# A fused three-block layer on one core: causal scores in 32-row tiles, and the bounded-score check three pairs earlier

## The edit

The causal attention now has four steps per half instead of eight. A step computes eight heads: two products, each of 32 rows of keys (four heads) with queries masked by the head's rank within the group of four, into two banks that lie side by side. One exponential and one causal mask then cover both banks. All four groups of a sequence share one masked query tile, made by VectorE alone in two operations of 128x512 per half; its buffer lies over the saved output of the cross attention, and the wait for the key copies goes to the point where half a's tokens are split for the experts. The check for bounded scores moves from pair 0 to pair 13 of the batch in front, the bound sum from pair 11 to pair 10, and the first two score tiles of batch 0 are issued ahead of their check. The lists of places follow.

```diff
-ST = HB * G
+ST = HB * G // 2
+        ranksel = place("ranksel", [P, GH])
-        starts = [region("khi"), region("kx", 1)]
-        qblk = place_half("qblk", [P, HB, H, T], starts)
-        starts = [region("qx"), starts[1]]
+        starts = [region("po_sb"), region("po_sb", 1)]
+        qblk = place_half("qblk", [P, HB, GH, T], starts)
+        starts = [region("qx"), region("kx", 1)]
-        PREPARE = (0, 1, 2, 3, 4, 5, 6, 7, 8, 9, 11)
+        PREPARE, CHECK = (0, 1, 2, 3, 4, 5, 6, 7, 8, 9, 10), 13
         TAIL_PE = [NT * 2 + m for m in (2, 5, 8, 14, 16, 25, 27, 29)] + [
-            NT * 3 + m for m in (0, *range(2, 10), 10, 11, 13, 14, 16, 20, 22, 23, 24, 25, 26, 28)]
+            NT * 3 + m for m in (0, 2, 4, 6, 8, 10, 12, 14, 16, 19, 21, 22, 23, 24, 26, 28)]
-        PLACES_PE = [0, 1.4, 2.4, 8, 9.6, 13.7, 17.2, 18.4, 21.5, *(24 + 1.2 * st for st in range(ST)), 34.5, 35.7, 37.5,
-                     39, 40.2, 43.8, 45, 45.9, 46.8, 47.7, 48.6, 50, 54.5, 56]
+        PLACES_PE = [0, 1.4, 2.4, 8, 9.6, 13.7, 17.2, 18.4, 21.5, *(23 + 2.2 * st for st in range(ST)), 33.2, 35,
+                     36.5, 37.7, 41.3, 42.5, 43.4, 44.3, 45.2, 46.1, 47.5, 52, 53.5]
...
# GpSimd, tail
-                pool.wait_ge(qk_saved[a], 2)
-                if a == 0:
-                    for g in range(G):
-                        pool.wait_ge(k_rep[g], K_REP * B)
-                for g in range(G):
-                    causal_q_group(pool, a, 1, g).then_inc(qblk_pool[a], 1)
-                    pool.wait_ge(qblk_pool[a], g + 1)
-                yield
...
# VectorE, tail
-                if a == 0:
-                    for g in range(G):
-                        dve.wait_ge(k_rep[g], K_REP * B)
+                for b in range(HB):
+                    dve.tensor_tensor(qblk[a][:, b, :, :], qT2[a][:, bass.ts(b, T)].unsqueeze(1).broadcast_to([P, GH, T]),
+                                      ranksel[:, :].unsqueeze(2).broadcast_to([P, GH, T]),
+                                      ALU.mult).then_inc(qblk_ready[a], 1)
                 dve.wait_ge(bound2_sums[a], 1)
...
-                for g in range(G):
-                    causal_q_group(dve, a, 0, g).then_inc(qblk_dve[a], 1)
...
                 dve.wait_ge(normed_saved[a], 4)
+                if a == 0:
+                    for g in range(G):
+                        dve.wait_ge(k_rep[g], K_REP * B)
...
# ScalarE, tail
-                    nc.scalar.activation(e2[a][b][:, GH * g:GH * g + GH, :].rearrange("p i q -> p (i q)"),
-                                         bank((BY, BZ)[st % 2]), ACT.Exp).then_inc(e2_exp[a], 1)
+                    nc.scalar.activation(e2[a][b][:, 2 * GH * pair:2 * GH * pair + 2 * GH, :].rearrange("p i q -> p (i q)"),
+                                         ps[:, BY:BY + 2, :].rearrange("p n q -> p (n q)"), ACT.Exp).then_inc(e2_exp[a], 1)
...
# TensorE, tail
-                    if st >= 2:
-                        pe.wait_ge(e2_exp[a], st - 1)
+                    else:
+                        pe.wait_ge(e2_exp[a], st)
...
+                    def causal(n, rows, start):
+                        return mm(bank(BY + n), kT2[a][rows, bass.ts(b, T)],
+                                  qblk[a][rows, b, :, :].rearrange("p i q -> p (i q)"), start=start, stop=True,
+                                  skip_group_check=True)
...
                     with pe.Else():
-                        mm(bank(out), keys, queries, start=True, stop=True).then_inc(s2_ready[a], 1)
+                        for n, rows in groups:
+                            last = causal(n, rows, True)
+                        last.then_inc(s2_ready[a], 1)
...
-                    if st == G:
+                    if st == 2:
                         pe.wait_ge(po2_saved[a], 1)
...
                 for st in range(ST):
                     causal_scores(st)
-                    if st >= 2:
-                        causal_values(st - 2)
+                    if st >= 1:
+                        causal_values(st - 1)
                     yield
...
# TensorE, cross attention
-            shift(0, 0)
             pe.wait_ge(v_ready, 2)
+            for m in range(2):
+                scores(0, 0, m, signal=scores_early)
+            shift(0, 0, 0)
...
-                    if j == 0 and b >= 1:
-                        shift(b, b % 2)
-                    scores(b, b % 2, 2 * j)
-                    scores(b, b % 2, 2 * j + 1)
+                    if (b, j) != (0, 0):
+                        scores(b, b % 2, 2 * j)
+                        scores(b, b % 2, 2 * j + 1)
...
+                    if b + 1 < B and j == CHECK:
+                        shift(b + 1, 1 - b % 2, NT * b + 2 * j + 2)
```

More of the change, by code:

```diff
@@ L144, in build @@
         fast2 = place("fast2", [P, 2], I32)
-        rmax2 = place("rmax2", [P, 2, GH])
+        rmax2 = place("rmax2", [P, 2 * GH])
         rsum = place("rsum", [P, B, H])
@@ L216, in build @@
         v_proj, v_ready = sem("v_proj"), sem("v_ready")
-        k_first = sem("k_first")
+        k_first, scores_early = sem("k_first"), sem("scores_early")
         k_rep = [sem(f"k_rep{g}") for g in range(G)]
@@ L235, in build @@
         qkv_out, qk_saved, v2_ready = sem2("qkv_out"), sem2("qk_saved"), sem2("v2_ready")
-        qblk_dve, qblk_pool = sem2("qblk_dve"), sem2("qblk_pool")
+        qblk_ready = sem2("qblk_ready")
         bound2_asked, bound2_sums, fast2_ready = sem2("bound2_asked"), sem2("bound2_sums"), sem2("fast2_ready")
@@ L268, in build @@
         HID_BANKS, OUT = (2, 3, 6, 7), 4
-        PREPARE = (0, 1, 2, 3, 4, 5, 6, 7, 8, 9, 11)
+        PREPARE, CHECK = (0, 1, 2, 3, 4, 5, 6, 7, 8, 9, 10), 13
         TAIL_PE = [NT * 2 + m for m in (2, 5, 8, 14, 16, 25, 27, 29)] + [
-            NT * 3 + m for m in (0, *range(2, 10), 10, 11, 13, 14, 16, 20, 22, 23, 24, 25, 26, 28)]
-        TAIL_ACT = [TAIL_PE[n] // 2 * 2 + 1 for n in (1, 4, 7, *range(9, 17), 20, 23, 24, 25, 26)]
-        PLACES_PE = [0, 1.4, 2.4, 8, 9.6, 13.7, 17.2, 18.4, 21.5, *(24 + 1.2 * st for st in range(ST)), 34.5, 35.7, 37.5,
-                     39, 40.2, 43.8, 45, 45.9, 46.8, 47.7, 48.6, 50, 54.5, 56]
[L280 to L285, removed]
+            NT * 3 + m for m in (0, 2, 4, 6, 8, 10, 12, 14, 16, 19, 21, 22, 23, 24, 26, 28)]
+        TAIL_ACT = [TAIL_PE[n] // 2 * 2 + 1 for n in (1, 4, 7, *range(9, 9 + ST), 10 + ST + 1, *range(13 + ST + 1, 17 + ST + 1))]
+        PLACES_PE = [0, 1.4, 2.4, 8, 9.6, 13.7, 17.2, 18.4, 21.5, *(23 + 2.2 * st for st in range(ST)), 33.2, 35,
+                     36.5, 37.7, 41.3, 42.5, 43.4, 44.3, 45.2, 46.1, 47.5, 52, 53.5]
+        PLACES_ACT = [1.9, 10.8, 19.7, *(24.2 + 2.2 * st for st in range(ST)), 36.9, 43.5, 44.5, 45.5, 46.5, 56.7]
+        PLACES_DVE = [0.7, 3.2, 5.3, 8.6, 12, 14.3, 16.4, 17.8, 20.5, 21.9, 29.5, 34.5, 35.5, 38.4, 40.1, 41.5, 44.1, 45, 45.9,
+                      46.8, 47.7, 49, 50.7, 52.5, 54, 54.4, 59.8]
+        PLACES_POOL = [5, 16, *(25 + 2.2 * st for st in range(ST)), 39.5, 50.5]
+        BESIDE_POOL = 2 + ST + 1
+        BESIDE_PE, SHIFT_DVE, SAVE_DVE, BESIDE_DVE = len(TAIL_PE), 7, 10, 23
         EXPERTS_A = [2.6, 3.3, 4, 4.7, 5.5, 6.4, 8.8, 11, 11.7, 12.4, 13.9, 14.6, 15.3, 17.3, 19, 19.8, 22, 22.8, 35.2, 36.2,
@@ L309, in score_buf @@
             return ps[:, 2 * (m % 2):2 * (m % 2) + 2, :]
[L311 to L316, removed]
         block = ctx.enter_context(nc.Block())
@@ L453, in tail @@
                 yield
-                pool.wait_ge(qk_saved[a], 2)
-                if a == 0:
-                    for g in range(G):
-                        pool.wait_ge(k_rep[g], K_REP * B)
-                for g in range(G):
-                    causal_q_group(pool, a, 1, g).then_inc(qblk_pool[a], 1)
-                    pool.wait_ge(qblk_pool[a], g + 1)
-                yield
                 for st in range(ST):
-                    b, g = st // G, st % G
+                    b, pair = st // 2, st % 2
                     pool.wait_ge(e2_exp[a], st + 1)
-                    e2_of = e2[a][b][:, GH * g:GH * g + GH, :]
+                    e2_of = e2[a][b][:, 2 * GH * pair:2 * GH * pair + 2 * GH, :]
                     pool.affine_select(out=e2_of, in_=e2_of, compare_op=ALU.is_ge, fill=0.0, base=0,
-                                       pattern=[[0, GH], [1, T]], channel_multiplier=-1).then_inc(e2_ready[a], 1)
+                                       pattern=[[0, 2 * GH], [1, T]], channel_multiplier=-1).then_inc(e2_ready[a], 1)
                     yield
@@ L606, in _ @@
             dve.memset(bqs[:, :, :], 0.0).then_inc(bq_cleared, 1)
-            dve.memset(ones2[0:1, :], 1.0)
+            dve.memset(ones2[:, :], 1.0)
             link(dve.memset(low_rows[:, :], 0.0))
@@ L621, in _ @@
             dve.wait_ge(consts_ready, 2)
+            link(dve.tensor_reduce(ranksel[:, :], headsel[:, :].rearrange("p (g i) -> p i g", g=G), AX.X, ALU.add))
             dve.wait_ge(in_bq, 12 * 16)
@@ L845, in causal_shifts @@
```

(88 more changed lines are left out.)

## What the kernel has to compute

```python
x = x + xattn(layernorm(x), ctx)          # 16 heads, 4 x 128 queries, 2048 keys, width 96 -> 128
h = layernorm(x)
h = h + min_gru(rmsnorm(h), Wg, bg, Wv, bv, Wd, bd)
q, k, v = split(rmsnorm(h) @ Wqkv.T)      # 16 heads of 8
scores = einsum('bhqd,bhkd->bhqk', q, k) / sqrt(8)   # causal within 128 tokens
h = h + (softmax(where(mask, scores, min)) @ v) @ Wo.T
h = h + glu_ffn(rmsnorm(h))
x = x + h
z = layernorm(x)
x = x + top2_of_8_experts(z)
```

## Baseline

| what | value |
|---|---|
| profiled execution, its own time | 316.3 us |
| its span | 314.6 us |
| mean granted clock of TensorE | 0.945 |
| TensorE matmul busy | 276.0 us (88%) |
| ScalarE busy | 170.7 us (54%) |
| VectorE busy | 138.6 us (44%) |
| GpSimd busy | 39.5 us (13%) |
| TensorE's share of the chain of waits | 71% |
| copy of one 128x512 bank by VectorE, line 738 | 0.688 us |
| granted clock, 172 to 196 us | 0.82 |
| granted clock, 196 to 314 us | 1.00 |

### Profiler output for the unedited kernel

One profiled execution on the slowest core, in us unless ns is written; L12 is line 12 of the kernel. 1 busy time (PEld: TensorE's weight loads), 2 busy tenths in 40 slices (PEclk: granted clock), 3 DMA queues, 4 the chain that ended last, 5 costly groups with the idle time before them and its releaser, 6 DMA issues.

```text
span 314.6 us, 8452 instructions
## 1 busy us (share of the span) xinstructions
PE 276.0 (88%) x3603; PEld 205.5 (65%) x3603; DVE 138.6 (44%) x352; ACT 170.7 (54%) x242; POOL 39.5 (13%) x60
## 2 busy tenths in 40 slices
PE   7968999959999979999862499999889899989995
PEld 2646875647865758866651144777688726988994
DVE  5672437204347007375510880234477732665121
ACT  1334667973678945767771075886445243324440
POOL 3500001000000000000000773000010552000000
PEclk9975999997999969999996599999999999999999
DMA  6389891888601988101999940000000000000000
GB/s 165 51 180 163 113 244 46 102 148 121 141 2 15 129 131 119 19 3 19 128 140 123 358 179 2 2 2 2 3 2 1 0 5 2 1 2 17 2 0 17
DMA packets 5682, 22.79 MB, mean 72 GB/s; under 512 B 2355, under 2 KB 2964, under 8 KB 3540
## 3 DMA queue, kind: packets, MB, share of 16 engines
q1 hardware_dynamic: 5542, 21.96, 37.8%
q10 hardware_dynamic: 96, 0.20, 0.3%
HBM read 9.17 MB, written 0.26 MB: 30 GB/s over the span
## 4 chain that ended last, share of the span: by engine, by line
PE 71%; SPq 7%; DVE 6%; issue 6%; ACT 5%; DMA 3%; POOL 0%; DVEq 0%; ACTq 0%
PE ps L1078 15%; PE ps L1064 12%; PE ps L1319 9%; SPq L325 7%; PE ps L1230 6%; PE ps L992 5%; ACT probs L503 5%; PE ps L999 4%; PE ps L1007 3%; PE ps L1266 2%; PE ps L1297 2%; DMA ctxT<-in_ctx 2%; PE ps L1299 2%; PE ps L1298 2%; PE ps L1241 2%
## 5 line engine op out<-in xcount | busy, mean ns | idle before, releaser
L503 ACT ACTIVATE probs<-ps 128x1024 f32<-128x1024 f32 x128 | 123.6, 1023 | 53.2 <-PE ps L1064 52.3
L1078 PE MATMUL ps<-probs,vx 128*9 128x128 f32 x2048 | 71.6, 280 | 3.0 <-issue 2.7
L1064 PE MATMUL ps<-qx,kx 49*128 49x256 f32 x512 | 53.6, 321 | 10.7 <-issue 5.5
L1078 PEld LDWEIGHTS ps<-probs,vx 128*9 128x9 f32 x2048 | 50.5, 92 | 14.1 <-issue 4.1
L1064 PEld LDWEIGHTS ps<-qx,kx 49*128 49x128 f32 x512 | 37.4, 195 | 32.7 <-issue 17.3
L558 ACT ACTIVATE hid<-ps 128x256 f32<-128x256 f32 x64 | 22.7, 383 | 20.6 <-PE ps L1299 20.6
L1319 PE MATMUL ps<-w,hid 128*128 128x128 f32 x256 | 32.2, 276 | 1.8 <-DVE y L944 1.7
L1319 PEld LDWEIGHTS ps<-w,hid 128*128 128x128 f32 x256 | 30.2, 192 | 2.5 <-issue 2.5
L444 POOL TENSOR_TENSOR rstd<-rstd,neg_half 128x2 f32<-128x2 f32 (+1 forms) x8 | 6.2, 776 | 162.7 <-DVE rstd L789 89.9
L1297 PE MATMUL ps<-tThi,w1hi 128*128 128x256 f32 x64 | 19.7, 308 | 1.0 <-ACT hid L558 0.4
L944 DVE SCALAR_TENSOR_TENSOR y<-ps,gates,y 128x128 f32<-128x128 f32 x32 | 9.7, 345 | 22.3 <-PE ps L1319 22.3
(11 more groups left out here) (207 smaller groups left out, 315.5 us busy)
## 6 DMA issues: line engine op xcount, KB each, us to landing
kx<-khi SPq DMA_DIRECT2D x60, 128.0 KB, 4.7
w<-in_w SPq DMA_DIRECT2D x2, 2048.0 KB, 12.2
kx<-klo SPq DMA_DIRECT2D x30, 128.0 KB, 4.4
ctxT<-in_ctx SPq DMA_DIRECT2D x4, 768.0 KB, 7.4
wa<-in_wa SPq DMA_DIRECT2D x1, 960.0 KB, 8.0
kx<-khi SPq DMA_DIRECT2D x6, 64.0 KB, 2.5
xb<-in_x SPq DMA_DIRECT2D x1, 256.0 KB, 2.7
wout<-in_wout SPq DMA_DIRECT2D x1, 256.0 KB, 7.8
```

The lines of the kernel that those rows point to most:

```text
L503: nc.scalar.activation(probs[:, m % NBUF_P, :].rearrange("p (a n) -> p a n", a=2), score_buf(m), ACT.Exp).then_inc(probs_ready, 1)
L1064: last = mm(ps[:, 2 * (m % 2) + p, bass.ts(n, 2 * T)], kx[rows, par, g, k:k + P], qx[rows, b, g, :, :].rearrange("p i q -> p (i q)"), star ...
L1078: last = mm(ps[32 * i:32 * i + VW, PO + par, bass.ts(g, T)], vx[:, par, 2 * t + n, GH * g + i, :], probs[:, m % NBUF_P, bass.ts(4 * (i // ...
```

## Timing with the edit

The edit cost 1.4% of the run time.

The changed kernel takes 326.69 us (median of 20 runs, 319.65 to 332.44) where the kernel before takes 320.87 us (20 runs, 315.39 to 324.71). The ratio of the comparable runs is 1.0141, with a 95% interval of 1.0076 to 1.0206: it is slower by 1.4%. (The ratio leaves disturbed executions out; the medians hold all of them.)

The account below looks back on a forecast made before the run. The prediction took TensorE to set the end, with batch 3 held by VectorE's expert-weight split. Savings of 5.1 us (half a), 1 us (start) and 1.5 us (later checks), less 0.3 us (half b), gave 7.3 us: 314.5 us, range 309 to 319.

Parts of the forecast that it names:

- the one for half b's stage: Half b's causal attention: scores, exponential and mask become a chain with a single pair of banks; 0.3 us lost.
- Half a: Batch 3's causal stage: the fifth cross-attention pair starts 6.3 us earlier, less about 1.2 us for low clock; 5.1 us saved.
- the 7.96 us wait for the key copies: Before half a's first causal product in batch 3: TensorE's idle time shrinks to about 1.4 us, for reading the flag.
- a new wait for VectorE's split of the expert weights: Half a's second-sequence values wait some 5 us: the split ends at 187.95 us, so pair five starts at 189.3 us.
- The low clock behind: Batch 3, after the new wait in half a: slow TensorE products take back about 1.2 us.
- The checks: Score-bound checks: about 1 us saved by issuing first scores early, plus 1.5 us at the later checks.
- 1 us at the start: First check, batch 0: issuing the first scores ahead of it saves about 1 us of 1.41 us.
- 1.5 us at the three later checks: ScalarE idles up to 5.34 us there, but the jump and stall move to pair 13; 0.5 us saved each.
- The strongest way to the other side: Both halves: serial 32-row products, half b steps 0.8 us longer, half a's stall fully replaced by the split wait; about 324 us.

## Looking back

### Why the prediction was wrong

It forecast 314.5 us (309 to 319), 7.3 us less than the 321.9 us then measured for the kernel before; the kernel after takes 326.7 us, slower by 1.4%.

The main cause is in half b's causal attention. The change computes its scores with products over 32 rows of TensorE where there were 128, and while TensorE runs these its clock falls from 2.4 to 1.2 GHz (granted 1.00 to 0.50). With that alone done to the kernel before, one changed line in half b (the one-line kernel) and not one wait added, the kernel took 328.3 us where it had taken 321.5 us; the clock fell to 0.50 in a stretch in which TensorE was busy for 10.00 of 10.00 us. With the rest of the change kept and half b as before, the kernel took 316.3 us against 321.5 us, with the clock at 1.00 in the stage. So the rest of the change gains 5.2 us, and half b's part costs 10.4 us (326.7 against 316.3 us).

The step that failed is the one for half b's stage: it took 0.3 us lost, for the chain of product, exponential and mask with a single pair of banks, and nothing for the clock, which stood at 1.00 in that stretch of the trace before. Between the two traces the changed kernel went from 4.8 us ahead to 2.9 us behind, 7.7 us lost. About half of that is the clock's, by single executions: with sixteen unused 128-row products added behind the four wide steps, the clock stayed at 1.00, the same part of the trace lost 3.8 us and not 7.7 us, and the median fell from 326.7 to 321.3 us. The rest is the chain with its waits of 1.38, 0.93 and 0.41 us, the expert work that no longer fits beside it and, in that kernel, the unused products; these were not parted.

The Trainium skill, "TensorE: Matmul & The Clock Gate", section "Part 1: The HAM clock gate", lets the clock follow how busy TensorE has been. By that rule the one-line kernel should have kept 2.4 GHz as the kernel before did: in the first 5 us of the stage TensorE was busy for 4.57 of 5.10 us in the one and for 4.75 of 5.00 us in the other. The records show a fall to 0.50 right behind in the one and 1.00 throughout in the other, so the busy time of the profile does not tell the two apart, and the measurement decides.

The other steps, one by one. Together they forecast 7.6 us of gain; with half b as before, 5.2 us were measured.

- Half a: the 7.96 us wait for the key copies vanishes, and a new wait for VectorE's split of the expert weights takes part of it back. The end point held closely, the way to it less so. The fifth cross-attention pair of batch 3 was forecast for 189.3 us and started at 188.3 us; 0.46 us of idle time stayed before the first product, where 1.4 us was taken. The copy that half a waits for started at 186.5 us. But the wait for it was 1.22 us and not some 5 us, and 2.36 us of idle time that nobody had forecast, and whose cause is open, stand before the third step. The low clock behind cost more than the 1.2 us taken: the pair started 7.3 us earlier than before, and by the end of the batch 4.8 us were left. What was saved in batch 3 was 4.0 us between the traces (0.8 us ahead before, 4.8 us ahead after), against 5.1 us.
- The checks: 1 us at the start and 1.5 us at the three later checks were taken. With the moved checks alone the kernel took 319.9 us against 320.9 us, a ratio of 1.001 with an interval of 0.995 to 1.008: a gain of 2.5 us lies outside that interval (0.995 is 1.6 us), no gain inside it. In the trace of the changed kernel the idle time of ScalarE behind the check of batch 1 is 0.98 us and no longer 5.34 us. But in the trace with the moved checks alone, 2.7 us gained around batch 1's check are followed by 1.3 us lost ahead of batch 2's second pair and 2.3 us lost ahead of batch 3's first. From pair 11 to pair 15 of the batch in front, where the bound sum and the check now stand, the three batches take 2.8, 2.5 and 3.5 us longer than before. In batch 3 some 3.2 us are won back, so that from batch 0's fifth pair to the end of batch 3 the trace is 2.1 us shorter in all (183.6 against 185.7 us), near the 1.5 us taken for the later checks. The median of the whole kernel shows 1.0 us, within the noise.
- The start, 3.1 us later at batch 0's fifth pair in the trace after, was put to neither side. That pair starts at 38.2 us in the trace before, but at 42.8 us in the one-line kernel, which differs from it only in half b; the difference between two executions there is as large as the one to be explained, so it says nothing of the change.
- The strongest way to the other side, 32-row products that run one after the other and 0.8 us more for each step in half b, named the right half of the kernel and, in its first part, the wrong reason: the two products run side by side (four records of two products in 1.13 us, against 1.12 us for two records of one 128-row product). The second part is near the waits of 1.38, 0.93 and 0.41 us. The Trainium skill, "TensorE: Matmul & The Clock Gate", section "Part 3: Packing small matmuls", has such tiles overlap, and this trace agrees. The time given for that way, 324 us, was 2.7 us short; it came that near without the clock, which is luck.

How the loss divides between the clock and the waits of the four wide steps is not settled to the microsecond. Eight narrow 32-row steps took 323.5 us, four wide ones 326.7 us. Expert steps laid between the wide ones brought 321.1 us although the clock fell to 0.51 in that stretch, and its trace does not show where the time was won. Nor do the runs tell whether the few rows as such bring the clock down or the alternation of 32-row with 128-row products (the value products between them use 128 rows in every kernel). In half a of the changed kernel, where cross-attention products of 49 rows stand between, the first two 32-row steps ran at 1.00; the clock fell there only behind the 2.36 us of idle time, and which of the two brought it down is open. Whether the fall comes also with 64 rows, with other types, or with four 32-row products at once, was not tried.

### What to carry to other kernels

Here a product over 32 rows took as long as one over all 128 (1.12 us), and it cost the clock of what ran beside and behind it: price a smaller tile at both levels of the clock, not by its records at the full one. Where a stage changes the shape of TensorE's products, read the granted clock of that stretch before and after first, ahead of any chain of waits. When the clock is suspected, add unused full-row products and look at the granted clock as well as the time: useful work in the same place brought the same time here (321.1 and 321.3 us) with the clock still down, so the time alone names no cause. The surest test was to put the one suspected line into the kernel before. And when a wait goes, look for what comes next on the same engine's list; here it was a weight split whose end could be read off the trace beforehand.

### What the runs showed of the hardware

- Zero rows are not free to leave out. Queries that are zero outside their 32 rows, multiplied over 128 rows, kept the clock at 1.00; the same products over the 32 rows alone, with the same sums and order, ran at 1.00 from the first product at 256.94 us up to 262 us and at 0.50 from there to 272 us (products of 1.12 us before, of 2.07 us from 264.15 us on).
- The busy share of TensorE in the profile and its granted clock can part: busy for 10.00 of 10.00 us in the one-line kernel, and for 14.00 of 14.00 us with expert steps between the wide ones, at clocks of 0.50 and 0.51.
- With the change in, the mean granted clock of a whole run was 0.901 (median of 20 runs), against 0.935 for the kernel before (31 runs) and 0.937 with half b as before the change (4 runs). Over the 20 runs of the changed kernel, time and clock go together (correlation -0.82). That fits a spread (319.65 to 332.44 us) that is in good part the clock's, but does not show it.
